# Cross attention and a mixture of experts on one core: routing steps in other units, two moment buffers, one-instruction row copies, eight result buffers

**Trace summary.** The page is one execution under the profiler, slowest core; times in us unless marked ns, Lnnn a source line. Parts: engine busy times, 40 slices in busy tenths (PEclk is TensorE's granted clock), DMA queues, the critical chain, the costliest instruction groups (busy, mean ns, idle before and its releaser), DMA issues.

```text
span 531.9 us, 19074 instructions
## 1 busy us (share of the span) xinstructions
PE 407.3 (77%) x7130; PEld 320.9 (60%) x7131; DVE 353.8 (67%) x784; ACT 294.5 (55%) x692; POOL 258.7 (49%) x365
## 2 busy tenths in 40 slices
PE   0647767799979797979797959689789989999400
PEld 0313433577767585757575748577678878989400
DVE  4896677478777776768696655567566666666335
ACT  1224547567867474747464757336567767776300
POOL 2699950023343737373646575777244344444410
PEclk9967889699998989998899989899899999999955
DMA  9433322000000101010002201214322122220069
GB/s 265 152 99 100 117 85 105 2 4 4 4 4 9 39 14 33 14 34 19 28 20 69 63 26 53 62 62 133 87 63 57 48 60 60 60 63 32 30 193 290
DMA packets 38684, 35.40 MB, mean 67 GB/s; under 512 B 4208, under 2 KB 33776, under 8 KB 38480
## 3 DMA queue, kind: packets, MB, share of 16 engines
q1 hardware_dynamic: 31184, 19.08, 13.0%
q0 software_dynamic: 5696, 13.64, 7.7%
q10 hardware_dynamic: 1728, 1.60, 1.0%
HBM read 21.55 MB, written 12.75 MB: 64 GB/s over the span
## 4 chain that ended last, share of the span: by engine, by line
PE 31%; POOL 16%; issue 16%; DVE 14%; DMA 14%; ACT 4%; SPq 3%; ACTq 1%; DVEq 1%; POOLq 0%
DMA ys<-qc,early 9%; POOL slots L511 7%; PE M L664 5%; PE M L667 3%; POOL ys L521 3%; PE R L787 3%; PE R L634 2%; DVE rden L1122 2%; PE M L575 2%; PE R L773 2%; DMA kc<-ys 2%; DVE early L1069 2%; PE M L578 2%; PE R L642 2%; PE R L774 2%
## 5 line engine op out<-in xcount | busy, mean ns | idle before, releaser
L521 POOL DMA_INDIRECT ys<-qc,early x78 | 77.6, 994 | 83.9 <-DMA ys<-qc,early 45.4
L1115 DVE TENSOR_REDUCE negx<-R 128x8 f32<-128x1024 f32 x64 | 78.0, 1219 | 29.5 <-PE R L642 29.2
L1307 DVE TENSOR_TENSOR pr<-vz,pr 128x512 f16<-128x512 f32 x78 | 54.2, 694 | 50.0 <-ACT pr L974 49.9
L974 ACT ACTIVATE pr<-vz 128x512 f16<-128x512 f32 x78 | 49.1, 629 | 52.1 <-DVE vz L1302 50.9
L511 POOL DMA_INDIRECT slots<-rows,posi x64 | 64.5, 1007 | 23.7 <-issue 18.5
L954 ACT ACTIVATE pr<-R 128x1024 f32<-128x1024 f32 x64 | 65.9, 1029 | 13.0 <-PE R L652 11.7
L1302 DVE SCALAR_TENSOR_TENSOR vz<-R,qc 128x512 f32<-128x512 f32 x78 | 53.6, 687 | 20.7 <-ACT qc L969 11.5
L787 PE MATMUL R<-wdx,pr 128*128 x936 | 61.3, 224 | 4.0 <-DVE pr L1307 3.9
L787 PEld LDWEIGHTS R<-wdx,pr 128*128 128x128 f16 x936 | 57.2, 101 | 6.2 <-issue 5.0
L664 PE MATMUL M<-pr,vz 128*32 128x128 f32 x1024 | 56.1, 293 | 3.5 <-DVE oT L1128 1.9
L667 PE MATMUL M<-pr,oz 128*32 128x128 f32 x1024 | 54.3, 285 | 0.0
(11 more groups left out here) (197 smaller groups left out, 1026.1 us busy)
## 6 DMA issues: line engine op xcount, KB each, us to landing
early<-slots SPq DMA_DIRECT2D x39, 132.0 KB, 2.3
kc<-ys SPq DMA_DIRECT2D x16, 256.0 KB, 4.6
x<-in_x SPq DMA_DIRECT2D x4, 512.0 KB, 8.6
ctxT<-in_ctxT SPq DMA_DIRECT2D x8, 256.0 KB, 3.4
rows<-in_wgT POOLq DMA_DIRECT2D x4, 512.0 KB, 4.5
rows<-in_wuT POOLq DMA_DIRECT2D x4, 512.0 KB, 4.2
wdx<-in_wdT SPq DMA_DIRECT2D x1, 2048.0 KB, 8.3
out<-x SPq DMA_DIRECT2D x8, 256.0 KB, 4.5
```

The lines of the kernel that those rows point to most:

```text
L521: pool.indirect_dma_start(out=ys[:, :], out_offset=bass.IndirectOffsetOnAxis(ap=xt[:, ring, h, P:P + 1].bitcast(I32), axis=0), in_=yw[:, p ...
L1115: dve.tensor_reduce(negx[:, half, 64 * half:64 * half + 64].rearrange("p (i w) -> p i w", i=2)[:, :, 0:HG], R[:, 2 * (u % 3):2 * (u % 3) + ...
L1307: dve.tensor_tensor(hidl[:, 2 * par + hf], hid[:, 2 * par + hf], hidh[:, 2 * par + hf], ALU.subtract).then_inc(s_hl, 1)
```

**Timings so far.**

| what | value |
|---|---|
| median of 3 runs | 534.27 us (530.9 to 537.22) |
| profiled execution | 533.74 us, its span 531.9 us |
| TensorE busy (PE) | 407.3 us, 77% |
| VectorE busy (DVE) | 353.8 us, 67% |
| ScalarE busy (ACT) | 294.5 us, 55% |
| GpSimd busy (POOL) | 258.7 us, 49% |
| mean granted TensorE clock | 0.907 of full speed |
| attention units | about 98 to 297 us |
| first result scatter to last | 316.8 to 506.7 us |

**Task.**

```python
x = x + xattn(layernorm(x), ctx, ctx)      # 16 heads of 8, causal, with biases
x = x + moe(layernorm(x))

def xattn(q, k, v):
    q, k, v = q @ wq.T + bq, k @ wk.T + bk, v @ wv.T + bv      # split into 16 heads
    s = where(causal, q @ k.T / sqrt(8), -inf)
    return (softmax(s) @ v) @ wo.T + bo

def moe(t):                                 # 4096 tokens, 8 experts, hidden size 512
    top_v, top_i = top_k(t @ gate.T, 2)
    p = softmax(top_v)
    return sum over the two chosen experts e: p[e] * ((silu(t @ wg[e].T) * (t @ wu[e].T)) @ wd[e].T)
```

**Change tried.** Most of the routing steps move by one unit, `rank` and the fourth scatter by two; the result scatters of the first tiles get a table of their own (four of them in units 6, 7, 12 and 14 of the expert tiles, the others behind the last unit of routing). `mv2` has two buffers. The two copies of a normalised row are one activation with a broadcast input. There are eight buffers of weighted results, in the space of `kc`, and the final inputs `yin` move to that of `qc`.

```diff
-YR = 4
+YR = XR
+EARLY = 4
 def u_tokens(q):
-    return 8 * q + 16 if q < NQ - 1 else SLOT + 6
+    return 8 * q + 17 if q < NQ - 1 else SLOT + 6
 def u_rows(b):
-    return 2 * b + 14 - b % 4 if b < NB - 4 else SLOT + 5 + b % 4 // 2
+    return 2 * b + 15 - b % 4 if b < NB - 4 else SLOT + 5 + b % 4 // 2
 def u_turn(b):
-    return 2 * b + 15 - b % 4 if b < NB - 4 else SLOT + 7
+    return 2 * b + 16 - b % 4 if b < NB - 4 else SLOT + 8
 def u_logits(b):
-    return 2 * b + 16 - b % 4 if b < NB - 4 else SLOT + 9
+    return 2 * b + 17 - b % 4 if b < NB - 4 else SLOT + 9
 def u_choose(q, half):
-    return 8 * q + 18 + 2 * half if q < NQ - 1 else SLOT + 10
+    return 8 * q + 19 + 2 * half if q < NQ - 1 else SLOT + 10
 def u_count(q):
-    return 8 * q + 21 if q < NQ - 1 else SLOT + 11
+    return 8 * q + 22 if q < NQ - 1 else SLOT + 11
 def u_rank(q):
-    return 8 * q + 22 if q < NQ - 1 else SLOT + 13
+    return 8 * q + 24 if q < NQ - 1 else SLOT + 13
 def u_place(q):
-    return 8 * q + 24 if q < NQ - 1 else SLOT + 14
+    return 8 * q + 25 if q < NQ - 1 else SLOT + 14
 def u_scatter(q, i):
-    return (8 * q + 25 if q < NQ - 1 else SLOT + 15) + i
+    return 8 * q + (25, 26, 27, 30)[i] if q < NQ - 1 else SLOT + 15 + i
+def u_result(j):
+    return SLOT + (6, 7, 12, 14)[j]
...
-        mv2 = sb("mv2", [P, 4, 2])
+        mv2 = sb("mv2", [P, 2, 4, 2])
-        yw = after_q[:, 6144:6144 + 2 * YR * TW].bitcast(F32).rearrange("p (n h d) -> p n h d", n=YR, h=2)
+        yw = kc[:].rearrange("p g t -> p (g t)")[:, 0:2 * YR * TW].bitcast(F32).rearrange("p (n h d) -> p n h d", n=YR, h=2)
...
-                if u >= SLOT + 4 and (u - SLOT) % 2 == 0:
-                    j = (u - SLOT - 4) // 2
+                for j in due(u, u_result, EARLY):
                     add(j, j % XR, j % YR, 0)
-            for j in range((LAST - SLOT - 4) // 2 + 1, 2 * XR):
+            for j in range(EARLY, 2 * XR):
                 add(j, j % XR, j % YR, 32 * ((j - 1) // XR + 1) if j > K1 else 0)
...
-                for k in range(2):
-                    ins = act.activation(rows[:, q % 2, i, k, 0:P], x[:, b, :], ACT.Identity,
-                                         scale=y2[:, i:i + 1], bias=nmr[:, i:i + 1])
-                ins.then_inc(s_rows, 1)
+                act.activation(rows[:, q % 2, i, :, 0:P], x[:, b, :].unsqueeze(1).to_broadcast([P, 2, P]), ACT.Identity,
+                               scale=y2[:, i:i + 1], bias=nmr[:, i:i + 1]).then_inc(s_rows, 1)
...
                 dve.wait_ge(s_x2, b + 1)
-                after(dve, s_inv, q)
+                after(dve, s_inv, q - 1)
                 dve.bn_stats(st2[:, i, :], x[:, b, :]).then_inc(s_ra, 1)
                 dve.wait_ge(s_ra, 2 * b + 1)
-                dve.bn_aggr(mv2[:, i, :], st2[:, i, :]).then_inc(s_ra, 1)
+                dve.bn_aggr(mv2[:, q % 2, i, :], st2[:, i, :]).then_inc(s_ra, 1)
             def variance(q):
                 dve.wait_ge(s_ra, 8 * q + 8)
-                dve.tensor_scalar(var2[:], mv2[:, :, 1], EPS, None, ALU.add).then_inc(s_vr, 1)
+                after(dve, s_inv, q)
+                dve.tensor_scalar(var2[:], mv2[:, q % 2, :, 1], EPS, None, ALU.add).then_inc(s_vr, 1)
```

More of the change, by code:

```diff
@@ L274, in build @@
         done = tb1[:, 368:377]
-        yin = kc[:].rearrange("p g t -> p (g t)")[:, 0:16 * GT].bitcast(F32).rearrange(
+        yin = after_q[:, 0:16 * GT].bitcast(F32).rearrange(
             "p (n k b d) -> p n k b d", n=4, k=2, b=GB)
@@ L472, in inverse_root @@
                 pool.wait_ge(s_nw, c + 5)
-                pool.tensor_tensor(t2[:], y2[:], mv2[:, :, 0], ALU.mult).then_inc(s_nw, 1)
+                pool.tensor_tensor(t2[:], y2[:], mv2[:, q % 2, :, 0], ALU.mult).then_inc(s_nw, 1)
                 pool.wait_ge(s_nw, c + 6)
@@ L1004, in _ @@
                 for r in range(XR):
-                    tile(h * XR + r, r, h * 32 + (32 if r > YR else 0))
+                    tile(h * XR + r, r, h * 32 - (0 if r else 32))
             for j in range(NT // XR * XR, NT):
```

**Predicted.** The prediction took the attention steps (100 to 290 us) as bound by TensorE. From 534 us it subtracted 17 us for five waits and 4 us for the overlap of routing and experts, giving 513 us, range 503 to 524.

**Effect.** Change in run time: +1.2%.

The changed kernel takes 543.84 us (median of 4 runs, 539.48 to 552.77), the kernel before 534.55 us in the same comparison. The ratio is 1.0122 with a 95% interval of 1.0064 to 1.0179: slower by 1.2%. The profiled execution took 544.78 us, with a span of 542.7 us; the profiled span of before was 531.9 us.

A forecast was written before the change was run, and what follows sets the result against it.

The forecast's parts named there:

- TensorE's six waits for the count: In the attention, TensorE waits six times, 20.8 us, for GpSimd's `pre`; rank two steps behind the count should end this.
- 3.4 us for each group: In the attention, the gain taken for each of five TensorE waits for `pre`, 17 us in all.
- the second buffer of moments: In the attention, it was to remove VectorE's 14.2 us of waiting for `nmr`.
- the sixth wait: Before the first expert tile: no gain taken, since the last scatter it needs moves two steps later and the wait returns.
- the five other gains (17 us): In the attention, five of TensorE's six waits for `pre` shrink, by 3.4 us each.
- The term for the overlap of routing and experts: Where routing and expert tiles overlap: result writes off the scatters' way and eight result buffers give 2 to 6, taken 4 us.
- The way to a slower kernel: Expert tiles: results 4 to 7 written after the last scatter delay loads some 5 us per tile, ending near 541 us.
- The row copies: On ScalarE, the row copies (0.87 to 0.89 us for two) lose about half, off the path.

**Why the prediction was wrong.**

The prediction said 513 us (503 to 524) and gave a slower kernel 4 chances in 100. The kernel took 543.84 us, against 534.55 us before; below, the times that a variant gained are counted from 542.89 us, the median of three of its four runs.

**The main cause.** The change moves the fourth scatter of each group of four batches from unit 8 q + 28 to 8 q + 30. The row buffer that it reads is written again, two groups later, by ScalarE in unit 8 q + 31, and such a scatter lands 2.5 us after its issue (median). So ScalarE waited about 4 us in front of the first row copy of five groups (20.2 us together), and in its program order the exponentials stood behind it. That is as much as the change had removed (20.8 us), and the first expert tile came at 294.92 us, against 295.43 before. With that scatter alone put back, the changed kernel took 519.86 us: 23.0 us less, and 2.9% faster than before. With it put back only for the first four groups it took 529.74 us, so some 13 us of it were the attention's waits, and 9.9 us the same scatter's delay where the experts begin.

**Why it became slower, and not equal.** In the profiled executions two places behind the attention account for it. In tile 4 ScalarE waited 8.57 us for the fourth scatter of the sixth group (group 5, counted from 0), in front of the row copies of the last group: from 0.5 us ahead of the kernel before the changed one fell 3.9 us behind. And the padding stores began at 371.09 us instead of 361.87, so tile 13 came 9.2 us late, of which 3.2 us were there at tile 12. At the end the two executions differ by 10.8 us.

**What was right.** TensorE's six waits for the count (20.8 us) were real cost, and two units between count and rank remove them: none is left in the attention of the changed kernel, nor with the fourth scatter put back. That 3.4 us for each group would be won is near what was measured where no new wait took it back: a group of eight units takes 22.6 us with the scatter put back, and about 25.8 us before (two inverse roots in the old trace start at 207.21 and 233.00 us). These 3.2 us hold the second buffer of moments and the shorter row copy too; their shares were not parted. With the fourth scatter put back and result 4 written earlier the kernel took 509.40 us, inside the range of the prediction: the sum was near what the idea can give, but not for this change as it was made.

**The step that failed.** The prediction followed the late fourth scatter to one reader only, the load of the first tile. It gave up the sixth wait for that, which was right in kind: TensorE waited 5.6 us for tile 0. But it took the five other gains (17 us) as free, without asking who else waits for the scatter's landing. The buffer's next writer did, one unit behind. In the kernel before, that writer stood in unit 8 q + 30, two units behind the scatter in 8 q + 28, and did not wait. The diff moves the scatter by two units and the copy by one, so one unit is left between them, and the 17 us came back as ScalarE's 20.2 us.

**The term for the overlap of routing and experts.** The prediction took 4 us of gain from result writes out of the scatters' way and from eight buffers. The kernel before with that part alone took 535.77 us, 1.0020 of before with an interval that holds 1: tiles 0 to 12 ran 5.7 us faster (68.6 us against 74.2) and the wait for tile 13 took it back. In the changed kernel the late result 4 was a loss: with it written in front of the last scatters the kernel took 536.40 us, 6.5 us less, and with the fourth scatter put back as well 509.40 us, 10.5 us less than with the scatter alone put back.

**The way to a slower kernel.** It was named as late results 4 to 7, with some 5 us for each of four or five tiles and 541 us. The number came near by luck, mostly through other things. Of the late results only tile 13 lost much, about 6 us more than tile 12, and not for want of a buffer of its own: SyncE issues the padding behind the load of tile 12, and that load waits for result 4. Padding began at 371.09 us, against 361.87 before, though the table that it needs was finished at 361.98 us. The larger loss, the row buffer, was not named at all.

**The row copies.** One activation of 256 columns takes 0.61 us where two of 128 took 0.87 to 0.89 us: a third less rather than half, and off the path.

**What is left open.** TensorE's waits for `oT`, which VectorE writes, grew from 8.0 to 17.5 us in all with the change (20.5 us with the scatter put back). They are short, 1.4 us at most, and what a unit's bound is now was not tried. With the fourth scatter put back a wait of 5.66 us stays in tile 4. Part of it seems to come from the rank, which stands two steps behind the count, so that the positions made from it are ready later: GpSimd waited for them in front of the sixth group's first scatter (6.94 us in the changed kernel, 5.52 us with the fourth scatter put back, none before). No run moved the rank alone, so this is not shown. Nor was a third row buffer tried, which would remove the row copy's wait in another way.

**What to carry to other kernels.**

When a step that reads a buffer is moved later, list everyone who waits for its end, the next writer of the buffer first, and count the distance in steps of the schedule after all moves, with the transfer's landing time added: here one unit of about 2.8 us (22.6 us for eight) was too short for a pair of scatters that needs about 4 us from its first issue until the second has landed. The waits that a change removes are worth their time only if no new one of the same size stands in the same step. In a queue that works in program order a late load also delays what stands behind it and has nothing to do with it.

**What was not expected of the hardware.**

In the changed kernel a scatter of 128 rows takes GpSimd 0.96 us and 0.30 us until the next one, so a pair takes 2.5 us. Each lands 2.5 us after its issue in the median (2.3 to 4.2 us). The pair is thus about 4 us from its first issue to the release of its buffer (in one case from 259.90 us until the row copy at 263.79), longer than a unit of the attention (2.8 us). The eight padding stores take SyncE 8.77 us to issue, over 1 us each, while the last of them lands in 2.1 us: issue, and not the transfer, makes the padding long.
